# The last two routed chunks in two token halves, and a last layer norm in three groups without a negated mean

## The chip, the cores and the metric

The kernel runs on all 8 cores of one Trainium2 chip. Each core works on one sequence of 512 tokens and shares nothing with the others. The metric is the device time in microseconds (us) of the slowest core. The engines are named as in the profile: PE (TensorE, matrix multiplication), PEld (its weight loads), DVE (VectorE), ACT (ScalarE), POOL (GpSimd) and SP (SyncE, which issues most transfers).

## What is computed

The reference is a Mamba-2 style mixer (input layer norm, projection, causal convolution, chunked scan, gated output projection), then a mixture of experts. Only the second half and the end matter here, for a sequence of 512 tokens with 256 features:

```python
h = layernorm(x1)                                    # 512 x 256
comb = top-4 of softmax(h @ router_w.T), normalised  # 512 x 16
g = einsum('nh,ehi->eni', h, w_gate)                 # 16 experts, 176 hidden columns each
u = einsum('nh,ehi->eni', h, w_up)
y = einsum('eni,eih->enh', silu(g) * u, w_down)
routed = einsum('enh,ne->nh', y, comb)
shared = silu(h @ sh_gate) * (h @ sh_up) @ sh_down   # 704 hidden columns
ffn = routed + sigmoid(h @ sh_gate_w) * shared
out = x1 + (ffn - mean(ffn)) / sqrt(var(ffn) + 1e-5)
```

All is float32. A product is made of three passes with operands split into a high and a low part (fp32r): high*high, high*low and low*high.

## The kernel before

The hidden columns of the experts are cut into **chunks** of 128: chunks 0 to 5 are the shared expert, chunks 6 to 27 the routed ones (22 of them, `r = c - 6`). `STEPS` lists what is worked on: steps 0 to 11 are the shared chunks in two token halves of 256 tokens, steps 12 to 33 one routed chunk each over all 512 tokens. So the last two routed chunks, 26 and 27, are steps 32 and 33.

A step `s` goes through these stages, each named by its semaphore:

- `up(s)` on PE (L1088 to L1090): 12 matmuls, 6 for the gate into bank `p_g` (`g_filled`) and 6 for the up projection into bank `p_u` (`u_filled`).
- `silu_gate(s)` on ACT (L613, in place in PSUM).
- `hidden(s)` on DVE: the product with the routing weights `spread` (L999), then the product with the up projection (L1002).
- `hidden_high(s)` on ACT (L623): rounds to the high part, tile `seg_hi`. It may write a slot once `down` of the step that used it before is done; there are `H_SLOTS = 3` slots.
- `hidden_low(s)` on DVE (L1015): the low part, tile `seg_lo`.
- `down(s, qs)` on PE (L1395 to L1397): 3 matmuls for each quarter `q` of 128 tokens, added into that quarter's output bank (banks 6, 0, 5, 2 for q = 0 to 3).

The order of each engine is written out by hand and kept strictly; engines meet on semaphores. PE runs `down` two steps behind `up`, which hides the chain ACT, DVE, ACT, DVE between them. The last step has nothing behind it: after `up(33)` PE has only `down(31)` and `down(32)` of quarters 0 to 2 to do until `seg_lo` of step 33 is there.

The end of the kernel is the layer norm of the output banks. DVE takes statistics of each quarter (`final_stats`, L1060), aggregates two quarters at a time (`final_norm`, L1066), adds epsilon (`vef`, L1069) and negates the mean (`shiftf`, L1070). POOL raises `vef` to the power -0.5 (`rsf`, L458), ACT subtracts the mean from the bank (`centred_out`, stored in tile `x_norm`, L674), DVE multiplies by `rsf` and adds `x1` (L1082, tile `x_in`), and SP stores each quarter (L348) in the order 0, 1, 3, 2.

Of the kernel before, what the change touches and what calls it, by code (L numbers as in the profile page):

```python
# [12 lines left out]
LN_EPS = 1e-5  # L13
# [6 lines left out]
LAST_ORDER = (0, 1, 3, 2)  # L20
# [17 lines left out]
RAW_SLOTS, W_SLOTS, H_SLOTS, SPREAD_SLOTS = 3, 6, 3, 3  # L38
# [5 lines left out]
STEPS = [(c, half) for half in range(2) for c in range(SHARED_CHUNKS)] + [(c, None) for c in range(SHARED_CHUNKS, CHUNKS)]  # L44
FIRST_ROUTED = 2 * SHARED_CHUNKS

# [4 lines left out]
def last_step(c):  # L51

    return max(s for s, step in enumerate(STEPS) if step[0] == c)

# [43 lines left out]

def split_at(s):

    if s + SPLIT_AHEAD < W_SLOTS:
        return s + SPLIT_AHEAD
    c = STEPS[s + SPLIT_ROUTED_AHEAD][0] if s + SPLIT_ROUTED_AHEAD < len(STEPS) else 0
    return c if c >= W_SLOTS else None


def sandwich_kernel(nc, x, w_in, w_out, small_d, gates_w, moe_w, ident_d, causal_d, later_d, index_d, out):
# [44 lines left out]
    with whole:  # L152
# [85 lines left out]
        def slots(tensor, n):  # L238
            flat = tensor[:].rearrange("p a b -> p (a b)")
            return [flat[:, i * n:(i + 1) * n] for i in range(3)]  # L240
# [7 lines left out]
        centred_out = x_norm  # L248
        final = x_in
        stf = alloc("stf", [P, QS, 6]); mvf = alloc("mvf", [P, QS, 2])  # L250
        vef = alloc("vef", [P, QS]); rsf = alloc("rsf", [P, QS]); shiftf = alloc("shiftf", [P, QS])
# [46 lines left out]
        with nc.Block() as block:  # L298
            @block.sync
            def _(sp):  # L300
# [45 lines left out]
                for q in LAST_ORDER:  # L346
                    sp.wait_ge(sem("final_done"), LAST_ORDER.index(q) + 1)
                    sp.dma_start(out[tokens(q), :], final[:, q, :]).then_inc(sem("out_stored"), 16)  # L348
# [3 lines left out]
            def _(pool):  # L352
# [103 lines left out]
                for i in range(2):  # L456
                    pool.wait_ge(sem("vef_done"), i + 1)
                    nc.gpsimd.tensor_tensor(rsf[:, steps_of(i)], vef[:, steps_of(i)], power[:, 0:PAIR], ALU.pow).then_inc(sem("rsf_done"), 1)  # L458

            @block.scalar  # L460
            def _(act):
# [141 lines left out]
                def silu_gate(s):  # L603
                    c, half = STEPS[s]
                    b, cols = s % 2, columns(half)
                    act.wait_ge(sem("g_filled"), s + 1)
                    if s < FIRST_ROUTED:
                        if s >= 2:
                            act.wait_ge(sem("hidden_done"), s - 1)
                        rows = rows_of(s)  # L610
                        nc.scalar.activation(weighted[b][rows, cols], p_g[b][0:rows.stop - rows.start, cols], ACT.Silu).then_inc(sem("silu_g_done"), 1)  # L611
                    else:
                        nc.scalar.activation(p_g[b][:], p_g[b][:], ACT.Silu).then_inc(sem("silu_g_done"), 1)  # L613

                def hidden_high(s):
                    b, cols, rows = s % 2, columns(STEPS[s][1]), rows_of(s)
                    act.wait_ge(sem("hidden_done"), s + 1)
                    if s >= H_SLOTS:
                        act.wait_ge(sem("down_done"), s - H_SLOTS + 1)
                    else:  # L620

                        act.wait_ge(sem("cum_filled"), QS - 1)
                    nc.scalar.activation(h_hi[s % H_SLOTS][rows, cols], hidden_bank(s)[rows, cols], ACT.Copy).then_inc(sem("h_hi_done"), 1)  # L623
                    if split_at(s) is not None:
                        high_weights(split_at(s))
# [45 lines left out]

                for q in LAST_ORDER:
                    act.wait_ge(sem("shiftf_done"), q // PAIR + 1)
                    nc.scalar.activation(centred_out[:, q, :], out_cols(q), ACT.Identity, bias=shiftf[:, q:q + 1]).then_inc(sem("centred_out_done"), 1)  # L674

            @block.vector
            def _(dve):
# [311 lines left out]
                def hidden(s):  # L989
# [3 lines left out]
                    if c >= SHARED_CHUNKS:  # L993
# [5 lines left out]
                        nc.vector.tensor_tensor(weighted[b][:], p_g[b][:], spread[r % SPREAD_SLOTS][:], ALU.mult).then_inc(sem("weighted_done"), 1)  # L999
                        dve.wait_ge(sem("weighted_done"), r + 1)  # L1000
# [9 lines left out]
                def hidden_low(s):  # L1010
# [3 lines left out]
                    dst = h_hi[s % H_SLOTS][0:P - LAST_ROWS, cols] if is_half(s) else h_lo[s % H_SLOTS][:, cols]  # L1014
                    nc.vector.tensor_tensor(dst, hidden_bank(s)[rows, cols], f32(h_hi[s % H_SLOTS][rows, cols]), ALU.subtract).then_inc(sem("h_lo_done"), 1)  # L1015
# [27 lines left out]
                for s in range(EARLY, len(STEPS)):  # L1043
# [18 lines left out]
                def final_norm(i):  # L1062
                    dve.wait_ge(sem("stf_done"), (i + 1) * PAIR)
                    hold(dve)
                    for q in range(i * PAIR, (i + 1) * PAIR):
# [3 lines left out]
                    nc.vector.tensor_scalar(vef[:, steps_of(i)].unsqueeze(2), mvf[:, steps_of(i), 1:2], LN_EPS, None, ALU.add).then_inc(sem("vef_done"), 1)  # L1069
# [9 lines left out]
                for q in LAST_ORDER:  # L1079
                    dve.wait_ge(sem("rsf_done"), q // PAIR + 1)  # L1080
                    dve.wait_ge(sem("centred_out_done"), LAST_ORDER.index(q) + 1)
                    nc.vector.scalar_tensor_tensor(final[:, q, :], centred_out[:, q, :], rsf[:, q:q + 1], x1[:, q, :], ALU.mult, ALU.add).then_inc(sem("final_done"), 1)  # L1082

            @block.tensor
            def _(pe):
# [293 lines left out]
                def down(s, qs):  # L1379
# [4 lines left out]
                    hh, hl = h_hi[s % H_SLOTS][rows, :], h_lo[s % H_SLOTS][rows, :]  # L1384
                    pe.wait_ge(sem("h_lo_done"), s + 1)
                    for q in qs:
# [4 lines left out]
                        if is_half(s):  # L1391
                            nc.tensor.matmul(dst, h_hi[s % H_SLOTS][:, tokens(q)], w_hi[slot_of(c)][:, D_OFF:D_OFF + D_MODEL], start=False, stop=False, skip_group_check=True)
                            last = nc.tensor.matmul(dst, h_hi[s % H_SLOTS][:, tokens(q)], w_lo[slot_of(c)][:, D_OFF:D_OFF + D_MODEL], start=False, stop=True, skip_group_check=True)
# [3 lines left out]
                        last = nc.tensor.matmul(dst, hl[:, tokens(q)], hi, start=False, stop=(s in (EARLY - 1, FIRST_ROUTED - 1, len(STEPS) - 1)), skip_group_check=True)  # L1397
# [51 lines left out]
                last_up = len(STEPS) - 1  # L1449
                for s in range(len(STEPS)):  # L1450
# [8 lines left out]
                    if s >= 2 and s not in (EARLY, last_up):  # L1459
                        down_all(s - 2)  # L1460
# [3 lines left out]
                for q in range(QS - 1):  # L1464
                    down(last_up - 2, [q])
                    down(last_up - 1, [q])
                for q in range(QS - 1):
                    down(last_up, [q]).then_inc(sem("out_filled"), 1)
                q = QS - 1
                down(last_up - 2, [q])  # L1470
                down(last_up - 1, [q])
                down(last_up, [q]).then_inc(sem("out_filled"), 1)
# [44 lines left out]
```

## Time and profile before

| what | value |
|---|---|
| time, median of 3 runs | 180.8 us (180.58 to 181.5) |
| span of the profiled execution, slowest core | 179.0 us |
| spans of the 8 cores | 178.3 to 179.0 us |
| granted TensorE clock, the 8 cores | 0.991 to 0.998 |
| PE busy | 167.3 us, 93% of the span |
| DVE, ACT, POOL busy | 109.1, 90.7 and 85.4 us |
| DMA | 19.61 MB, mean 110 GB/s |

The span reaches from the first to the last instruction of one profiled execution; the median run is 1.8 us longer, and the profile gives no other time for its own execution. All times below are us from the start of that span. Matmuls are pipelined in the rows: a row's length is its latency, and the distance from one row's start to the next is what it costs PE. DVE and ACT rows overlap their neighbours a little for the same reason.

### The profile page before, as it was taken

How to read it: one execution, taken by the hardware profiler on the slowest of the kernel's cores; microseconds unless marked ns; L12 is line 12 of the kernel's file. 1: busy time of each engine (PE TensorE's matmuls, PEld its weight loads, DVE VectorE, ACT ScalarE, POOL GpSimd, SP SyncE). 2: the span in 40 equal slices, each digit the busy share in tenths (PEclk: the TensorE clock that was granted, in tenths of full speed). 3: DMA queues.
4: the chain of work that ended last, by engine and by line, in shares of the span. 5: the costliest groups of instructions: out<-in, count | busy, mean ns of one | idle time of the engine just before them, and what ended most of it. 6: DMA issues, size and time to landing. Idle time of an engine off the chain costs nothing.

```text
span 179.0 us, 2864 instructions; the slowest of 8 cores (178.3 to 179.0 us)
## 1 busy us (share of the span) xinstructions
PE 167.3 (93%) x1009; PEld 144.6 (81%) x1009; DVE 109.1 (61%) x247; ACT 90.7 (51%) x161; POOL 85.4 (48%) x80
## 2 busy tenths in 40 slices
PE   5999999996889999999999999999999999999960
PEld 4677767894879989978888888888888888888850
DVE  1459988977758459655457764444455545544473
ACT  3484999833824543582265464444444444443321
POOL 7385699866568400164345644444444444440011
PEclk9999999999999999999999999999999999999996
DMA  5881800003422410025858899577668799430003
GB/s 121 190 240 18 244 6 0 2 0 88 115 39 88 114 65 0 2 47 106 234 185 212 177 190 149 153 226 204 154 148 164 136 139 105 132 66 4 0 0 117
DMA packets 11215, 19.61 MB, mean 110 GB/s; under 512 B 1840, under 2 KB 4784, under 8 KB 11200
## 3 DMA queue, kind: packets, MB, share of 16 engines
q1 hardware_dynamic: 10768, 19.27, 47.4%
q10 hardware_dynamic: 432, 0.15, 0.4%
q8 instruction: 8, 0.13, 0.3%
q14 instruction: 7, 0.06, 0.1%
HBM read 18.86 MB, written 0.56 MB: 108 GB/s over the span
## 4 chain that ended last, share of the span: by engine, by line
PE 59%; DVE 11%; DMA 9%; ACT 6%; issue 6%; SPq 3%; POOL 2%; DVEq 1%; POOLq 1%; ACTq 0%
PE bank L1088 12%; PE bank L1090 12%; PE bank L1089 12%; PE bank L1395 6%; PE bank L1396 5%; PE bank L1397 5%; DMA win_raw<-in_W_in 5%; DMA win_raw<-in_moe 3%; PE bank L1284 3%; DVE bank L1002 2%; SPq L336 2%; DVE conv L730 1%; ACT conv L496 1%; DVE seg_lo L1015 1%; PE bank L1244 1%
## 5 line engine op out<-in xcount | busy, mean ns | idle before, releaser
L405 POOL TENSOR_TENSOR w_lo<-win_raw,w_hi 128x768 fp32r<-128x768 f32 x15 | 27.7, 1849 | 35.2 <-ACT w_hi L562 34.6
L623 ACT ACTIVATE seg_hi<-bank 128x512 fp32r<-128x512 f32 (+2 forms) x34 | 17.8, 523 | 43.6 <-DVE bank L1002 43.6
L405 POOL TENSOR_TENSOR win_lo<-win_raw,win_hi 128x768 fp32r<-128x768 f32 (+1 forms) x13 | 23.5, 1806 | 24.5 <-ACT win_hi L562 23.9
L1015 DVE TENSOR_TENSOR seg_lo<-bank,seg_hi 128x512 fp32r<-128x512 f32 (+1 forms) x32 | 19.4, 607 | 16.8 <-ACT seg_hi L623 16.5
L999 DVE TENSOR_TENSOR weighted<-bank,spread 128x512 f32<-128x512 f32 x22 | 15.2, 692 | 23.3 <-ACT bank L613 23.1
L1088 PE MATMUL bank<-xt_hi,win_hi 128*128 128x512 f32 (+1 forms) x76 | 28.2, 371 | 0.3
L1090 PE MATMUL bank<-xt_hi,win_lo 128*128 128x512 f32 (+1 forms) x76 | 27.7, 364 | 0.0
L1089 PE MATMUL bank<-xt_lo,win_hi 128*128 128x512 f32 (+1 forms) x76 | 27.7, 364 | 0.0
L1088 PE MATMUL bank<-xt_hi,w_hi 128*128 128x512 f32 (+1 forms) x70 | 25.4, 362 | 0.0
L1090 PE MATMUL bank<-xt_hi,w_lo 128*128 128x512 f32 (+1 forms) x70 | 25.1, 359 | 0.0
L1089 PE MATMUL bank<-xt_lo,w_hi 128*128 128x512 f32 (+1 forms) x70 | 25.1, 359 | 0.0
L1002 DVE TENSOR_TENSOR bank<-weighted,bank 128x512 f32<-128x512 f32 (+2 forms) x34 | 20.4, 601 | 5.9 <-ACT weighted L611 2.8
L613 ACT ACTIVATE bank<-bank 128x512 f32<-128x512 f32 x22 | 12.8, 584 | 11.8 <-PE bank L1090 11.8
L1395 PE MATMUL bank<-w_hi,seg_hi 128*128 128x256 f32 x60 | 17.0, 283 | 0.0
L1088 PEld LDWEIGHTS bank<-xt_hi,win_hi 128*128 128x128 f32 x76 | 14.3, 188 | 3.3 <-ACT b_tok L547 0.5
L1397 PE MATMUL bank<-w_hi,seg_lo 128*128 128x256 f32 x60 | 16.9, 282 | 0.0
L1396 PE MATMUL bank<-w_lo,seg_hi 128*128 128x256 f32 x60 | 16.9, 281 | 0.0
L1090 PEld LDWEIGHTS bank<-xt_hi,win_lo 128*128 128x128 f32 x76 | 14.3, 188 | 2.5
L1089 PEld LDWEIGHTS bank<-xt_lo,win_hi 128*128 128x128 f32 x76 | 14.3, 188 | 1.8
L1090 PEld LDWEIGHTS bank<-xt_hi,w_lo 128*128 128x128 f32 x70 | 13.2, 188 | 2.1
L1088 PEld LDWEIGHTS bank<-xt_hi,w_hi 128*128 128x128 f32 x70 | 13.2, 188 | 1.7
L1089 PEld LDWEIGHTS bank<-xt_lo,w_hi 128*128 128x128 f32 x70 | 13.2, 189 | 1.6
(207 smaller groups left out, 348.2 us busy)
## 6 DMA issues: line engine op xcount, KB each, us to landing
win_raw<-in_moe SPq DMA_DIRECT2D x27, 384.0 KB, 4.6
spread<-comb_scratch SPq DMA_DIRECT2D x7, 256.0 KB, 6.7
spread<-comb_scratch SPq DMA_DIRECT2D x4, 224.0 KB, 5.3
spread<-comb_scratch SPq DMA_DIRECT2D x4, 192.0 KB, 6.6
spread<-comb_scratch SPq DMA_DIRECT2D x4, 160.0 KB, 4.7
x_in<-in_x SPq DMA_DIRECT2D x2, 256.0 KB, 4.3
win_raw<-in_W_in SPq DMA_DIRECT2D x2, 256.0 KB, 7.5
win_raw<-in_W_in SPq DMA_DIRECT2D x1, 512.0 KB, 9.1
```

The lines of the kernel that those rows point to most:

```text
L405: nc.gpsimd.tensor_tensor(w_lo[slot_of(c)][:, w_cols(c)], raw[c % RAW_SLOTS][:, w_cols(c)], f32(w_hi[slot_of(c)][:, w_cols(c)]), ALU.subtr ...
L613: nc.scalar.activation(p_g[b][:], p_g[b][:], ACT.Silu).then_inc(sem("silu_g_done"), 1)
L623: nc.scalar.activation(h_hi[s % H_SLOTS][rows, cols], hidden_bank(s)[rows, cols], ACT.Copy).then_inc(sem("h_hi_done"), 1)
L999: nc.vector.tensor_tensor(weighted[b][:], p_g[b][:], spread[r % SPREAD_SLOTS][:], ALU.mult).then_inc(sem("weighted_done"), 1)
L1002: nc.vector.tensor_tensor(hidden_bank(s)[rows, cols], weighted[b][rows, cols], hidden_bank(s)[rows, cols], ALU.mult).then_inc(sem("hidden_ ...
L1015: nc.vector.tensor_tensor(dst, hidden_bank(s)[rows, cols], f32(h_hi[s % H_SLOTS][rows, cols]), ALU.subtract).then_inc(sem("h_lo_done"), 1)
L1088: nc.tensor.matmul(dst, lh, rh, start=start, stop=False)
L1089: nc.tensor.matmul(dst, lh, rl, start=False, stop=False)
L1090: return nc.tensor.matmul(dst, ll, rh, start=False, stop=stop)
L1395: nc.tensor.matmul(dst, hh[:, tokens(q)], hi, start=(s == (0, EARLY)[q // PAIR] and q % PAIR == 0), stop=False, skip_group_check=True)
L1396: nc.tensor.matmul(dst, hh[:, tokens(q)], lo, start=False, stop=False, skip_group_check=True)
L1397: last = nc.tensor.matmul(dst, hl[:, tokens(q)], hi, start=False, stop=(s in (EARLY - 1, FIRST_ROUTED - 1, len(STEPS) - 1)), skip_group_ch ...
```

## The change

Steps 32 and 33 (chunks 26 and 27 over all tokens) become four steps: 32 is chunk 26 and 33 is chunk 27 on tokens 0 to 255, 34 and 35 are the same chunks on tokens 256 to 511. `LAST_WHOLE` is 31. The columns of `silu_gate`, `hidden` and `hidden_low` are halved for these steps, `H_SLOTS` is 4, and steps 34 and 35 use the slots of 32 and 33 (`h_slot`). PE's order from step 32 on is written out anew. The last layer norm goes by `FINAL_GROUPS`: quarters 0 and 1 together, then 2, then 3. ACT makes `below_mean = mean - x` straight from the aggregated mean, so that the negated mean is gone, and DVE subtracts in the other sense (`reverse1`). The finish of quarter 0 stands ahead of the statistics of quarter 3 on DVE, and the stores go 0, 1, 2, 3.

```diff
-LAST_ORDER = (0, 1, 3, 2)
+FINAL_GROUPS = (slice(0, PAIR), slice(PAIR, QS - 1), slice(QS - 1, QS))
-RAW_SLOTS, W_SLOTS, H_SLOTS, SPREAD_SLOTS = 3, 6, 3, 3
+RAW_SLOTS, W_SLOTS, H_SLOTS, SPREAD_SLOTS = 3, 6, 4, 3
...
+def h_slot(s):
+
+    return (s if s < LAST_HALVES[1][0] else s - 2) % H_SLOTS
...
-                    nc.scalar.activation(centred_out[:, q, :], out_cols(q), ACT.Identity, bias=shiftf[:, q:q + 1]).then_inc(sem("centred_out_done"), 1)
+                for q in range(QS):
+                    act.wait_ge(sem("mvf_done"), final_group(q) + 1)
+                    nc.scalar.activation(below_mean[:, q, :], out_cols(q), ACT.Identity, bias=mvf[:, q, 0:1], scale=-1.0).then_inc(sem("below_mean_done"), 1)
...
-                    nc.vector.tensor_scalar(shiftf[:, steps_of(i)].unsqueeze(2), mvf[:, steps_of(i), 0:1], -1.0, None, ALU.mult).then_inc(sem("shiftf_done"), 1)
...
+                def finish(q):
+                    dve.wait_ge(sem("rsf_done"), final_group(q) + 1)
+                    dve.wait_ge(sem("below_mean_done"), q + 1)
+                    nc.vector.scalar_tensor_tensor(final[:, q, :], below_mean[:, q, :], rsf[:, q:q + 1], x1[:, q, :], ALU.mult, ALU.subtract, reverse1=True).then_inc(sem("final_done"), 1)
...
+                hidden(LAST_HALVES[1][1])
                 final_stats(0)
+                hidden_low(LAST_HALVES[1][1])
                 final_stats(1)
                 final_norm(0)
                 final_stats(2)
-                final_stats(3)
                 final_norm(1)
                 dve.wait_ge(sem("settled"), QS)
...
+                finish(0)
+                final_stats(3)
+                final_norm(2)
+                finish(1)
+                finish(2)
+                finish(3)
...
+                first, second = range(PAIR), range(PAIR, QS)
+                up(LAST_HALVES[0][0])
+                down(LAST_WHOLE - 1, first)
+                up(LAST_HALVES[0][1])
+                down(LAST_WHOLE, first)
+                up(LAST_HALVES[1][0])
+                down(LAST_HALVES[0][0], first)
+                up(LAST_HALVES[1][1])
+                for q in first:
+                    down(LAST_HALVES[0][1], [q]).then_inc(sem("out_filled"), 1)
+                for q in second:
+                    down(LAST_WHOLE - 1, [q])
+                    down(LAST_WHOLE, [q])
+                    down(LAST_HALVES[1][0], [q])
+                    down(LAST_HALVES[1][1], [q]).then_inc(sem("out_filled"), 1)
```

**PE, last downs.** In PE's order before, the last matmul of `up(33)` is followed by 18 matmuls of `down(31)` and `down(32)`; these are the last rows of those, the first wait on step 33's `seg_lo`, and what stands behind it (a row is line, operation, output and inputs, output shape, semaphores waited for):

```order
L1395 MATMUL bank5<-w_hi2,seg_hi 128x256 [waits h_lo_done]
L1396 MATMUL bank5<-w_lo2,seg_hi 128x256
L1397 MATMUL bank5<-w_hi2,seg_lo 128x256
L1395 MATMUL bank6<-win_hi,seg_hi 128x256 [waits h_lo_done]
L1396 MATMUL bank6<-win_lo,seg_hi 128x256
L1397 MATMUL bank6<-win_hi,seg_lo 128x256
L1395 MATMUL bank0<-win_hi,seg_hi 128x256 [waits h_lo_done]
```

In PE's order now, behind the last matmul of `up(35)` stand the two first quarters with step 33, and 9 matmuls of quarter 2 ahead of its own last step:

```order
L1109 MATMUL bank3<-xt_hi,win_lo 128x256
L1414 MATMUL bank6<-win_hi,seg_hi 128x256 [waits h_lo_done]
L1415 MATMUL bank6<-win_lo,seg_hi 128x256
L1416 MATMUL bank6<-win_hi,seg_lo 128x256
L1414 MATMUL bank0<-win_hi,seg_hi 128x256 [waits h_lo_done]
L1415 MATMUL bank0<-win_lo,seg_hi 128x256
L1416 MATMUL bank0<-win_hi,seg_lo 128x256
L1414 MATMUL bank5<-w_hi0,seg_hi 128x256 [waits h_lo_done]
```

So banks 6 and 0 (quarters 0 and 1) are now complete 3 and 6 matmuls behind the last `up` instead of 21 and 24. The last step's `seg_lo` is first needed 15 matmuls behind the last `up` (6 and 9) instead of 18, and it is made by a half-width chain.

**DVE, the last layer norm.** In DVE's order before, both statistics of a pair stand together, and all four finishes stand at the end:

```order
L1060 BN_STATS stf<-bank5 128x6 [waits out_filled]
L1060 BN_STATS stf<-bank2 128x6 [waits out_filled]
L1066 BN_AGGR mvf<-stf 128x2 [waits stf_done]
L1066 BN_AGGR mvf<-stf 128x2
L1069 TENSOR_SCALAR vef<-mvf 128x2 [waits mvf_done]
L1070 TENSOR_SCALAR shiftf<-mvf 128x2
L1082 SCALAR_TENSOR_TENSOR x_in<-x_norm,rsf,x1 128x256 [waits centred_out_done,rsf_done,settled]
L1082 SCALAR_TENSOR_TENSOR x_in<-x_norm,rsf,x1 128x256 [waits centred_out_done,rsf_done] x3
```

In DVE's order now, the first finish stands between the third and the fourth quarter's statistics, and the last hidden product's low part stands between the first two statistics:

```order
L1071 BN_STATS stf<-bank6 128x6 [waits out_filled]
L1026 TENSOR_TENSOR seg_lo<-bank3,seg_hi 128x256 [waits h_hi_done]
L1071 BN_STATS stf<-bank0 128x6 [waits out_filled]
L1078 BN_AGGR mvf<-stf 128x2 [waits stf_done]
L1078 BN_AGGR mvf<-stf 128x2
L1081 TENSOR_SCALAR vef<-mvf 128x2 [waits mvf_done]
L1071 BN_STATS stf<-bank5 128x6 [waits out_filled]
L1078 BN_AGGR mvf<-stf 128x2 [waits stf_done]
L1081 TENSOR_SCALAR vef<-mvf 128x1 [waits mvf_done]
L1086 SCALAR_TENSOR_TENSOR x_in<-x_norm,rsf,x1 128x256 [waits below_mean_done,rsf_done,settled]
L1071 BN_STATS stf<-bank2 128x6 [waits out_filled]
L1078 BN_AGGR mvf<-stf 128x2 [waits stf_done]
```

One aggregation, one epsilon of one column and three finishes stand behind the last statistics now, where two aggregations, epsilon, the negated mean and four finishes stood. POOL has one more power instruction: one of two columns and two of one column.

## Rows read from the trace of the kernel before

**Rows 1.** Page, part 2: granted TensorE clock in 40 slices, tenths.
```profile
PEclk9999999999999999999999999999999999999996
```

**Rows 2.** Timeline, PE: start us, length us, line, output and inputs, shape.
```profile
161.46 0.40 PE L1088 MATMUL bank<-xt_hi,w_hi 128*128 128x512 f32 x1
...
168.25 0.40 PE L1090 MATMUL bank<-xt_hi,win_lo 128*128 128x512 f32 x1
...
168.48 0.28 PE L1395 MATMUL bank<-w_hi,seg_hi 128*128 128x256 f32 x1
...
170.51 0.28 PE L1397 MATMUL bank<-w_hi,seg_lo 128*128 128x256 f32 x1
170.85 0.19 PEld L1395 LDWEIGHTS bank<-win_hi,seg_hi 128*128 128x128 f32 x1 [0.27 <-DVE seg_lo L1015]
...
172.97 0.27 PE L1397 MATMUL bank<-win_hi,seg_lo 128*128 128x256 f32 x1
```

**Rows 3.** Timeline, PE, a half-width step of the shared expert, six matmuls apart.
```profile
62.11 0.28 PE L1088 MATMUL bank<-xt_hi,win_hi 128*128 128x256 f32 x1
...
62.82 0.28 PE L1395 MATMUL bank<-win_hi,seg_hi 128*128 128x256 f32 x1
```

**Rows 4.** Timeline, step 33's chain on DVE and ACT.
```profile
168.75 0.70 DVE L1002 TENSOR_TENSOR bank<-weighted,bank 128x512 f32<-128x512 f32 x1 [0.17 <-PE bank L1090]
169.48 0.60 ACT L623 ACTIVATE seg_hi<-bank 128x512 fp32r<-128x512 f32 x1 [1.62 <-DVE bank L1002]
170.11 0.69 DVE L1015 TENSOR_TENSOR seg_lo<-bank,seg_hi 128x512 fp32r<-128x512 f32 x1 [0.67 <-ACT seg_hi L623]
```

**Rows 5.** Lines by form, 60 to 110 us, half-width: busy us, mean ns | idle.
```profile
L1002 DVE TENSOR_TENSOR bank<-weighted,bank 128x256 f32<-128x256 f32 x7 | 3.0, 425 | 2.2 <-ACT weighted L611 2.1
...
L623 ACT ACTIVATE seg_hi<-bank 128x256 fp32r<-128x256 f32 x7 | 2.7, 385 | 6.4 <-DVE bank L1002 6.4
L611 ACT ACTIVATE weighted<-bank 128x256 f32<-128x256 f32 x7 | 2.6, 374 | 0.5 <-PE bank L1090 0.5
```

**Rows 6.** Timeline, DVE, the last layer norm.
```profile
171.51 0.78 DVE L1060 BATCH_NORM_STATS2 stf<-bank 128x6 f32<-128x256 f32 x2 [0.71 <-PE bank L1397]
...
173.28 0.43 DVE L1060 BATCH_NORM_STATS2 stf<-bank 128x6 f32<-128x256 f32 x1
...
173.86 0.25 DVE L1066 BATCH_NORM_AGGREGATE mvf<-stf 128x2 f32<-128x6 f32 x2
174.14 0.17 DVE L1069 TENSOR_SCALAR vef<-mvf 128x2 f32<-128x2 f32 x1
...
174.68 0.48 DVE L1082 SCALAR_TENSOR_TENSOR x_in<-x_norm,rsf,x 128x256 f32<-128x256 f32 x1
...
175.35 0.48 DVE L1082 SCALAR_TENSOR_TENSOR x_in<-x_norm,rsf,x 128x256 f32<-128x256 f32 x1 [0.19 <-POOL rsf L458]
...
175.75 0.48 DVE L1082 SCALAR_TENSOR_TENSOR x_in<-x_norm,rsf,x 128x256 f32<-128x256 f32 x1
```

**Rows 7.** Timeline, POOL, the two powers of the last layer norm.
```profile
172.97 0.69 POOL L458 TENSOR_TENSOR rsf<-vef,power 128x2 f32<-128x2 f32 x1 [12.88 <-DVE vef L1069]
174.39 0.92 POOL L458 TENSOR_TENSOR rsf<-vef,power 128x2 f32<-128x2 f32 x1 [0.73 <-DVE vef L1069]
```

**Rows 8.** Lines by form, POOL, whole span: a small subtraction.
```profile
L433 POOL TENSOR_TENSOR rw_both<-rw_raw,rw_both 128x36 fp32r<-128x36 f32 x1 | 0.3, 272 | 0.0
```

**Rows 9.** Timeline, POOL and DVE near 54 us.
```profile
52.95 1.83 POOL L405 TENSOR_TENSOR win_lo<-win_raw,win_hi 128x768 fp32r<-128x768 f32 x1
...
54.12 0.68 DVE L844 SCALAR_TENSOR_TENSOR ve<-sse,mv 128x2 f32<-128x2 f32 x1
```

**Rows 10.** Timeline, SP: the issue of the four stores.
```profile
174.79 1.89 SPq L348 DMA_DIRECT2D out<-x_in  x4
```

**Rows 11.** Source line L348: from issue to landing of a store.
```profile
DMA to landing us min/median/max: 2.3/2.4/2.6
```

**Rows 12.** DMA issues of 156 to 158 us, the last spread load: size, us to landing.
```profile
spread<-comb_scratch SPq DMA_DIRECT2D x1, 256.0 KB, 4.9
```

More of the change, by code:

```diff
@@ L53, in last_step, with final_group @@
     return max(s for s, step in enumerate(STEPS) if step[0] == c)
+def final_group(q):
+    return next(i for i, qs in enumerate(FINAL_GROUPS) if q < qs.stop)
 def is_half(s):
@@ L239, in slots @@
             flat = tensor[:].rearrange("p a b -> p (a b)")
-            return [flat[:, i * n:(i + 1) * n] for i in range(3)]
+            return [flat[:, i * n:(i + 1) * n] for i in range(flat.shape[1] // n)]
         w_hi += slots(win_hi, W_COLS)
@@ L455, in _ @@
                     low_weights(c)
-                for i in range(2):
+                for i, qs in enumerate(FINAL_GROUPS):
                     pool.wait_ge(sem("vef_done"), i + 1)
-                    nc.gpsimd.tensor_tensor(rsf[:, steps_of(i)], vef[:, steps_of(i)], power[:, 0:PAIR], ALU.pow).then_inc(sem("rsf_done"), 1)
+                    nc.gpsimd.tensor_tensor(rsf[:, qs], vef[:, qs], power[:, 0:qs.stop - qs.start], ALU.pow).then_inc(sem("rsf_done"), 1)
             @block.scalar
@@ L612, in silu_gate @@
                     else:
-                        nc.scalar.activation(p_g[b][:], p_g[b][:], ACT.Silu).then_inc(sem("silu_g_done"), 1)
+                        nc.scalar.activation(p_g[b][:, cols], p_g[b][:, cols], ACT.Silu).then_inc(sem("silu_g_done"), 1)
                 def hidden_high(s):
@@ L1042, in _ @@
                 gated_after = {FIRST_ROUTED - 1: 0, FIRST_ROUTED: 1}
-                for s in range(EARLY, len(STEPS)):
+                for s in range(EARLY, LAST_HALVES[1][1]):
                     if s in before:
@@ L1062, in final_norm @@
                 def final_norm(i):
-                    dve.wait_ge(sem("stf_done"), (i + 1) * PAIR)
+                    qs = FINAL_GROUPS[i]
+                    dve.wait_ge(sem("stf_done"), qs.stop)
                     hold(dve)
-                    for q in range(i * PAIR, (i + 1) * PAIR):
+                    for q in range(qs.start, qs.stop):
                         last = nc.vector.bn_aggr(mvf[:, q, :], stf[:, q, :])
@@ L1396, in down @@
                         nc.tensor.matmul(dst, hh[:, tokens(q)], lo, start=False, stop=False, skip_group_check=True)
-                        last = nc.tensor.matmul(dst, hl[:, tokens(q)], hi, start=False, stop=(s in (EARLY - 1, FIRST_ROUTED - 1, len(STEPS) - 1)), skip_group_check=True)
+                        last = nc.tensor.matmul(dst, hl[:, tokens(q)], hi, start=False, stop=(s in (EARLY - 1, FIRST_ROUTED - 1, LAST_HALVES[q // PAIR][1])), skip_group_check=True)
                     return last
@@ L1447, in down_all @@
                     down(s, range(QS) if half is None else range(half * PAIR, (half + 1) * PAIR)).then_inc(sem("down_done"), 1)
-                last_up = len(STEPS) - 1
-                for s in range(len(STEPS)):
+                for s in range(LAST_WHOLE + 1):
                     if s == EARLY:
@@ L1458, in _ @@
                         turn_x2(1)
-                    if s >= 2 and s not in (EARLY, last_up):
+                    if s >= 2 and s != EARLY:
                         down_all(s - 2)
```

51 lines of the change are left out of this document (19 added, 32 removed).

## The prediction

> **What bounds the kernel now.** I read the clock first, then the end of PE's timeline, then the chain behind it, and the stores last. The granted clock is full in every slice but the last, which holds no matmuls to speak of [rows 1], so every matmul row may be used as it stands. From 161.46 PE goes through the last two chunks without a gap until 170.51; there it waits for step 33's `seg_lo`, starts again at 170.85 and ends at 172.97 + 0.27 = 173.24 [rows 2]. The reader is to see that this is PE's only wait in the stretch that the change rewrites: 0.34 us from one start to the next where 0.12 is usual, so 0.22 lost. Behind PE stands the layer norm on DVE and POOL. The fourth quarter's statistics start at 173.28, aggregation at 173.86, epsilon at 174.14 [rows 6]; the second power runs from 174.39 to 175.31 [rows 7]; two finishes wait for it, at 175.35 and 175.75, and the last ends at 176.23 [rows 6]. The four stores are issued from 174.79 to 176.68 [rows 10], each lands 2.3 to 2.6 us after its issue [rows 11], and the span ends at 179.0. So the time is PE until 173.24, then a serial tail of 5.8 us. What the change can give is the wait and what it takes out of the tail.
>
> **PE's work.** A `down` matmul costs (170.51 - 168.48) / 17 = 0.119 [rows 2]. From the first `up` matmul of step 32 at 161.46 to the last of step 33 at 168.25 there are 23 distances of 512 columns and 12 of `down`: (6.79 - 12 x 0.119) / 23 = 0.233 [rows 2]. A half-width `up` matmul costs (62.82 - 62.11) / 6 = 0.118 [rows 3]. The change turns 24 matmuls into 48: 48 x 0.118 = 5.66 against 24 x 0.233 = 5.60, so the split costs 0.06 on PE. The 48 `down` matmuls from 161.46 on stay 48. Without a wait the last one starts at 161.46 + 5.66 + 47 x 0.119 = 172.71, and with the few hundredths that rounding leaves, 172.73; it ends at 173.01. PE gains 0.23, the wait and a hundredth.
>
> **Is there a wait?** The half-width chain has 0.374 for silu, 0.385 for the high part and 0.425 for a DVE product [rows 5]; I take 0.42 for the other two DVE operations. From one to the next of DVE and ACT it takes 0.03 (168.75 + 0.70 to 169.48; 169.48 + 0.60 = 170.08 to 170.11), and 0.05 from `seg_lo` to PE (170.80 to 170.85) [rows 2, 4]. In step 35 the sixth gate matmul starts at 161.46 + 41 x 0.118 + 18 x 0.119 = 168.44 and ends at 168.72. Then silu runs to 169.12, first product to 169.57, second product 169.60 to 170.03 (its `up` bank is complete at 169.43, and 0.10 later it could start, so it doesn't wait), high part 170.06 to 170.44, low part 170.47 to 170.89, PE could take it at 170.94. PE comes to it at 161.46 + 48 x 0.118 + 33 x 0.119 = 171.05. So no wait, with a slack of only 0.11. The statistics of quarter 0, put ahead of the low part on DVE, need bank 6, complete at 169.78, and run from 169.96 to 170.39, while the high part is made: they are hidden. The other half steps have over 1 us of slack: they are 2.13 us apart on PE, with 1.27 us of DVE and 0.76 of ACT work each.
>
> **The tail.** Distances from rows 6: 0.15 from the end of statistics to aggregation (173.71 to 173.86), 0.25 for two aggregations, 0.17 for one (an estimate, as long as the small operation behind it), 0.03 to epsilon, 0.17 for that, 0.08 to POOL (174.31 to 174.39, rows 7), 0.69 for an undisturbed power, 0.04 from there to a finish, and 0.40 from one finish to the next. Quarter 1's statistics: 170.86 to 171.29; aggregation to 171.69; epsilon to 171.89; first power 171.97 to 172.66. Quarter 2's statistics 171.80 to 172.22 (bank 5 is complete at 171.58), epsilon to 172.74, second power from 172.82. The finish of quarter 0 starts at 172.70, so the fourth statistics can't start before 173.10; bank 2 is complete at 173.01 and reaches DVE 0.04 to 0.10 later: 173.09, say, against 173.28: 0.19 earlier. Then 0.43 + 0.15 + 0.17 + 0.03 + 0.17 + 0.08: the third power starts at 174.12 against 174.39, 0.08 more for the aggregation that is gone. The finishes of quarters 1 and 2 run meanwhile, from 173.95 and 174.35. The last finish follows the power alone, where two did before: 0.40 more. With a power of 0.92 as at 174.39 [rows 7] it starts at 175.08 and ends at 175.56, against 176.23: **0.67 us** gained (0.19 + 0.08 + 0.40). The negated mean cost nothing here: POOL's power starts ahead of its end, and ACT's work is done long before the power is.
>
> The one unknown is the power on one column. It isn't over 0.92. From below, a subtraction of 36 columns takes 0.27 [rows 8], so a short POOL operation can be that short. But the last finish can't start before 174.74, one distance behind the one before it: 0.34 earlier than above. So the gain lies between 0.67 and 1.01. The two powers of two columns differ (0.69 and 0.92) although they are alike, so part of the 0.92 is disturbance by the finishes beside it, which are fewer but still there now; I take the middle, **0.84 us**. The stores are issued when their quarter is done; SP is free long before the last one, and I leave its landing as it is (0.1 less, perhaps, with no other store 0.4 us ahead of it). The median is 1.8 us above the span, and I take the same distance: 180.8 - 0.84 = **180.0 us**.
>
> **Row against rule.** At 54.12 a small DVE operation with both inputs in SBUF takes 0.68 us and ends at 54.80, two hundredths behind POOL's subtraction, which ends at 54.78 [rows 9]: it was held until POOL was done. The Trainium skill (SBUF — State Buffer, "Who interferes with whom") says that such a DVE instruction and a GpSimd instruction that reads SBUF exclude each other for the whole instruction; by that, the trace agrees at 54 us. At 174.39 it doesn't hold for the whole length: the finish at 174.68 has both inputs in SBUF, lies inside the power and takes the usual 0.48 [rows 6, 7].
>
> **Rivals.** (1) *The lock bites.* The third power, ready at 174.12, finds the finish of quarter 1 running. If it waits for both finishes it starts at 174.75, ends at 175.44, and the last finish ends at 175.96; if it gets in between and holds the second back, the end is much the same. Gain 0.3: 180.5 us. For it: 54.12. Against it: 174.68, the same two operations. The rule just named gives this one. (2) *The tail gives it back.* The fourth statistics stand behind the finish of quarter 0, and this behind the first power; if that power is disturbed too (0.92), all moves 0.23 later, and with a wait on PE of 0.2 to 0.3 nothing is left but 0.2: 180.6 to 180.8. (3) *More than counted.* Both unknowns fall well and the last store, alone, lands 0.1 to 0.2 earlier: 179.5 to 179.7. (4) *Slower: PE waits for the last low part.* On DVE the low part of step 35 now stands behind quarter 0's statistics, which wait for PE, and PE needs it 0.11 us after it is done. Beyond these 0.11, every further microsecond comes straight on top, since quarters 2 and 3, two powers and the stores are all behind it. From 0.95 us late the kernel is slower than before, from 1.9 us by over 0.5%; 3 us would give 182.9. Late enough would be a chain held by its routing weights: the last spread tile is needed at 164.9 now instead of about 167.9. Against it: that load is issued between 156 and 158 and lands within 4.9 us [rows 12], which leaves 2 us, and PE needs step 33's product only at 167.9, another 2 us later. (5) *It doesn't do what it says*: the PE wait stays as 0.3 us in another place; that is in (2).
>
> **How the numbers follow.** My forecast (179.6 to 180.4) 0.64, the lock 0.12, giving it back 0.10, more than counted 0.06, slower 0.08. Faster by over 0.5% means under 179.9; about what a measurement of this kernel can tell from no change is those 0.5%. The forecast lies just above that line, so nearly half of its 0.64 falls below it, 0.32, with the 0.06: faster 0.38. The rest of it, the lock and the giving back are the same: 0.54. Slower 0.08. The range runs from 179.5, the best sum and a little scatter of the runs (0.9 us between the three of before), to 180.8, where rival (2) ends.
>
> **What would show it.** No PE wait over 0.2 us from 161 us on; the last matmul ending 0.2 to 0.3 earlier; `seg_lo` of the last half done at 170.9; the first statistics ahead of it; the third power starting at 174.1 with a length between 0.4 and 0.92; one finish behind it; the last store issued at 175.6 or a little before. Wrong would be: a power over 1 us or starting over 0.3 us late (the lock), a wait on PE at the third quarter's last step, or spread tiles landing late.

## The result, and the profile after

The changed kernel takes 180.08 us in the median of 5 runs (179.71 to 180.6), the one before 180.8 (180.58 to 181.5, 5 runs too). The ratio is 0.9955 with a 95% interval of 0.9936 to 0.9974: 0.8 us less, between 0.5 and 1.2. The median before was forecast to fall to 180.0. Whether the gain passes the 0.5% that the forecast drew its line at can't be told from these runs.

The whole time scatters by as much as the change is worth, so most of what follows is read from a shorter piece. **The tail** is the time from the start of step 31's second hidden product on DVE (L1002 before, L1013 after), the last thing that the change leaves alone, to the end of the last finish. On the 8 cores of one profiled execution each:

| kernel | start of step 31's product | tail |
|---|---|---|
| before | 159.71 to 160.80 | 15.93 to 15.94 |
| after | 159.35 to 161.00 | 15.17 to 15.21 |

The start of the piece moves by over a microsecond from core to core, its length by 0.01 to 0.04. The tail is **0.75 us** shorter, within 0.02 on every core. One core of after stands apart with 15.21; it is taken up with the power below. The rows of after below are those of its slowest core, which reaches step 31 late: its span is 178.8 us against 179.0, though its tail is 0.75 shorter. To compare with rows of before, subtract 0.60 from its times (160.90 - 160.30).

DVE's timeline after, from step 31's product (start us, length us, line, output and inputs, shape, and in brackets the idle time before it and its cause):

```profile
160.90 0.70 DVE L1013 TENSOR_TENSOR bank<-weighted,bank 128x512 f32<-128x512 f32 x1 [0.16 <-PE bank L1109]
...
170.26 0.43 DVE L1013 TENSOR_TENSOR bank<-weighted,bank 128x256 f32<-128x256 f32 x1
170.60 0.42 DVE L1071 BATCH_NORM_STATS2 stf<-bank 128x6 f32<-128x256 f32 x1
171.14 0.42 DVE L1026 TENSOR_TENSOR seg_lo<-bank,seg_hi 128x256 fp32r<-128x256 f32 x1
...
173.38 0.48 DVE L1086 SCALAR_TENSOR_TENSOR x_in<-x_norm,rsf,x 128x256 f32<-128x256 f32 x1
173.78 0.42 DVE L1071 BATCH_NORM_STATS2 stf<-bank 128x6 f32<-128x256 f32 x1
...
174.66 1.42 DVE L1086 SCALAR_TENSOR_TENSOR x_in<-x_norm,rsf,x 128x256 f32<-128x256 f32 x3
```

The statistics of quarter 0 lie in the gap in which ACT makes the high part; the fourth statistics start at 173.78, which is 173.18 in the time of [rows 6], against 173.28 there; the last finish ends at 174.66 + 1.42 = 176.08, which is 175.48 against 176.23.

POOL's powers after; the last two are of one column:

```profile
172.58 0.69 POOL L469 TENSOR_TENSOR rsf<-vef,power 128x2 f32<-128x2 f32 x1 [11.89 <-DVE vef L1081]
173.43 0.84 POOL L469 TENSOR_TENSOR rsf<-vef,power 128x1 f32<-128x1 f32 x1 [0.16 <-DVE vef L1081]
174.80 0.76 POOL L469 TENSOR_TENSOR rsf<-vef,power 128x1 f32<-128x1 f32 x1 [0.53 <-DVE vef L1081]
```

Against [rows 7]: the power that the end waits for starts at 174.80, or 174.20 in the time of before, against 174.39; it takes 0.76 instead of 0.92; and the last finish follows it alone.

PE's timeline after, at the place where the last low part is first needed, and its end:

```profile
171.46 0.19 PEld L1416 LDWEIGHTS bank<-w_hi,seg_lo 128*128 128x128 f32 x1
171.57 0.28 PE L1416 MATMUL bank<-w_hi,seg_lo 128*128 128x256 f32 x1
171.62 0.19 PEld L1414 LDWEIGHTS bank<-win_hi,seg_hi 128*128 128x128 f32 x1
171.69 0.32 PE L1414 MATMUL bank<-win_hi,seg_hi 128*128 128x256 f32 x1
171.85 0.28 PE L1415 MATMUL bank<-win_lo,seg_hi 128*128 128x256 f32 x1
...
173.40 0.28 PE L1416 MATMUL bank<-win_hi,seg_lo 128*128 128x256 f32 x1
```

And before, the two matmuls that follow 170.51 in [rows 2]:

```profile
170.86 0.38 PE L1395 MATMUL bank<-win_hi,seg_hi 128*128 128x256 f32 x1
171.08 0.28 PE L1396 MATMUL bank<-win_lo,seg_hi 128*128 128x256 f32 x1
```

Two steps from start to start usually take 0.24. Before, they took 0.35 and 0.22, so the wait cost 0.33 in all and not only the 0.22 that the first step shows; after, they take 0.12 and 0.16, so 0.04 is left of it. PE ends at 173.68, or 173.08 against 173.24, so only 0.16 to 0.17 of these 0.29 arrives there. The rest, 0.12, is what the split costs on PE. These distances are the same within 0.02 on all 8 cores.

The stores after, their landing (source line L359):

```profile
DMA to landing us min/median/max: 1.8/2.0/2.3
```

They land in 1.8 to 2.3 us instead of 2.3 to 2.6 [rows 11], but from the end of the last finish to the end of the span it is 178.8 - 176.08 = 2.72 us against 179.0 - 176.23 = 2.77. This is one core of each. Over the 8 cores the distance is 2.25 to 2.88 before (mean 2.62) and 2.14 to 2.72 after (mean 2.35). So the stores may have given some 0.1 to 0.3 us on top of the tail, but cores of one execution differ by more than that, and with one execution of each kernel it is not shown.

### The profile page after: what moved, and what is told of

The parts are those of the page before. It is cut to its first block, busy times and chain, and to the rows that moved or that the text cites. A ratio compares the mean times of both kernels' runs of the same rounds, so it can differ in the third digit from the quotient of the medians.

```text
span 178.8 us, 2929 instructions; the slowest of 8 cores (176.7 to 178.8 us)
## 1 busy us (share of the span) xinstructions
PE 166.6 (93%) x1033; PEld 145.6 (81%) x1033; DVE 110.4 (62%) x252; ACT 91.3 (51%) x165; POOL 85.9 (48%) x81
## 4 chain that ended last, share of the span: by engine, by line
PE 59%; DVE 12%; DMA 9%; ACT 7%; issue 6%; SPq 3%; POOL 2%; POOLq 0%; DVEq 0%; ACTq 0%
PE bank L1107 12%; PE bank L1109 12%; PE bank L1108 11%; PE bank L1414 5%; PE bank L1415 5%; PE bank L1416 5%; DMA win_raw<-in_W_in 5%; DMA win_raw<-in_moe 3%; PE bank L1303 3%; SPq L347 2%; DVE bank L1013 2%; DVE conv L741 1%; ACT conv L507 1%; PE bank L1263 1%; POOL w_lo L416 1%
## 5 line engine op out<-in xcount | busy, mean ns | idle before, releaser
L1010 DVE TENSOR_TENSOR weighted<-bank,spread 128x512 f32<-128x512 f32 (+1 forms) x24 | 15.5, 647 | 22.4 <-ACT bank L624 22.2
L1107 PE MATMUL bank<-xt_hi,win_hi 128*128 128x512 f32 (+1 forms) x80 | 28.9, 361 | 0.4 <-DVE bank L1013 0.3
L1109 PE MATMUL bank<-xt_hi,win_lo 128*128 128x512 f32 (+1 forms) x80 | 28.4, 355 | 0.0
L1109 PE MATMUL bank<-xt_hi,w_lo 128*128 128x512 f32 (+1 forms) x74 | 25.8, 349 | 0.0
L1108 PE MATMUL bank<-xt_lo,w_hi 128*128 128x512 f32 (+1 forms) x74 | 25.8, 349 | 0.0
L1013 DVE TENSOR_TENSOR bank<-weighted,bank 128x512 f32<-128x512 f32 (+2 forms) x36 | 20.8, 577 | 5.7 <-ACT weighted L622 2.8
L624 ACT ACTIVATE bank<-bank 128x512 f32<-128x512 f32 (+1 forms) x24 | 13.2, 548 | 11.0 <-PE bank L1109 11.0
L1108 PEld LDWEIGHTS bank<-xt_lo,win_hi 128*128 128x128 f32 x80 | 15.1, 188 | 1.7
L1109 PEld LDWEIGHTS bank<-xt_hi,w_lo 128*128 128x128 f32 x74 | 13.9, 188 | 1.9
L1107 PEld LDWEIGHTS bank<-xt_hi,w_hi 128*128 128x128 f32 x74 | 13.9, 188 | 1.6
L1108 PEld LDWEIGHTS bank<-xt_lo,w_hi 128*128 128x128 f32 x74 | 13.9, 188 | 1.5
```

Source lines behind the costliest of these rows:

```text
L624: nc.scalar.activation(p_g[b][:, cols], p_g[b][:, cols], ACT.Silu).then_inc(sem("silu_g_done"), 1)
L1010: nc.vector.tensor_tensor(weighted[b][:, cols], p_g[b][:, cols], spread[r % SPREAD_SLOTS][:, cols], ALU.mult).then_inc(sem("weighted_done" ...
L1013: nc.vector.tensor_tensor(hidden_bank(s)[rows, cols], weighted[b][rows, cols], hidden_bank(s)[rows, cols], ALU.mult).then_inc(sem("hidden_ ...
L1107: nc.tensor.matmul(dst, lh, rh, start=start, stop=False)
L1108: nc.tensor.matmul(dst, lh, rl, start=False, stop=False)
L1109: return nc.tensor.matmul(dst, ll, rh, start=False, stop=stop)
```

## Experiments

My theory after the result: the 0.75 us come from both parts together, and neither gives most of them alone. The halves complete the first two banks and move PE's end; the new order of the norm turns this into fewer operations behind the last power. The rivals were that one part carries it, that the finish put ahead of the fourth statistics holds them back, and that the power's length is chance. Each tail below is the range over the 8 cores of one execution, and times "in the time of before" are made by matching the start of step 31's product. The diffs are shortened. Three of these kernels ran six or ten times, and their whole time is given; the others ran once, and only their tails are read.

### The halves alone

```diff
-                    act.wait_ge(sem("mvf_done"), final_group(q) + 1)
-                    nc.scalar.activation(below_mean[:, q, :], out_cols(q), ACT.Identity, bias=mvf[:, q, 0:1], scale=-1.0).then_inc(sem("below_mean_done"), 1)
+                    act.wait_ge(sem("shiftf_done"), q // PAIR + 1)
+                    nc.scalar.activation(centred_out[:, q, :], out_cols(q), ACT.Identity, bias=shiftf[:, q:q + 1]).then_inc(sem("centred_out_done"), 1)
...
+                hidden_low(LAST_HALVES[1][1])
                 final_stats(0)
-                hidden_low(LAST_HALVES[1][1])
                 final_stats(1)
                 final_norm(0)
                 final_stats(2)
+                final_stats(3)
                 final_norm(1)
```

This is against the changed kernel; the finishes go back to the end too, and step 35's low part stands ahead of quarter 0's statistics.

> Only the token halves and PE's new order; the last layer norm as in the kernel before (two pairs, negated mean, stores 0, 1, 3, 2). I measure the tail: from the start of step 31's second hidden product on DVE to the end of the last finish, 15.93 to 15.94 us before on all 8 cores, 15.17 to 15.21 after. If the parts simply add, the halves give PE's wait, 0.13 to 0.2 us: tail 15.75 to 15.80, time 0.1% less, not to be told from before. If the halves were what matters (rival), the tail is 15.2 to 15.3.

Measured: tail 15.74 to 15.77, 0.18 less than before; time 0.9989 of before (0.9975 to 1.0003), not to be told from it. The halves alone give 0.18 of 0.75. PE's wait is nearly gone here too, and its end stands where it does in the changed kernel. The first power starts 0.66 earlier than before (171.95 - 159.95 = 12.00 us behind step 31's product instead of 172.97 - 160.30 = 12.67), but nothing that sets the end waits for it. The second still has two columns and takes 0.92, and two finishes follow it. The low part starts 0.88 behind step 35's second product whether quarter 0's statistics stand ahead of it or not, so these are hidden, as forecast.

```profile
172.76 0.43 DVE L1067 BATCH_NORM_STATS2 stf<-bank 128x6 f32<-128x256 f32 x1 [0.49 <-PE bank L1406]
...
174.83 0.88 DVE L1091 SCALAR_TENSOR_TENSOR x_in<-x_norm,rsf,x 128x256 f32<-128x256 f32 x2 [0.19 <-POOL rsf L465]
```

### The new layer norm alone

```diff
                 final_stats(2)
-                final_stats(3)
                 final_norm(1)
                 dve.wait_ge(sem("settled"), QS)
...
+                finish(0)
+                final_stats(3)
+                final_norm(2)
+                finish(1)
+                finish(2)
+                finish(3)
```

This is against the kernel before; the groups of the powers, ACT's subtraction and the order of the stores are those of the changed kernel.

> Only the new last layer norm (three groups, no negated mean, first finish ahead of the fourth statistics); chunks 26 and 27 whole as before. If the parts add, the norm gives the other 0.55 to 0.62 us: tail 15.3 to 15.4. My theory is that they do not: with whole chunks the first two banks come late, so the first power ends at 173.66 as before, the finish of quarter 0 waits for it on DVE with the fourth statistics queued behind, these start at 174.17 instead of 173.28, and the last finish ends at 176.46 instead of 176.23: tail 16.16, 0.2 us longer than before.

Measured: tail 16.17 to 16.22, **0.24 longer** than before; time 1.0022 of before (1.0005 to 1.004). The sum of the two parts is +0.06, and together they give -0.75. PE's last matmul of this kernel starts at 173.05 and the fourth statistics come only 1.2 us later:

```profile
173.85 0.48 DVE L1079 SCALAR_TENSOR_TENSOR x_in<-x_norm,rsf,x 128x256 f32<-128x256 f32 x1
174.25 0.43 DVE L1064 BATCH_NORM_STATS2 stf<-bank 128x6 f32<-128x256 f32 x1
```

With whole chunks the first two banks are complete 1.8 and 1.4 us before PE's end (171.19 + 0.28 and 171.55 + 0.28 against 173.24, in the kernel before), and the first power ends behind it, at 173.66. DVE then does one long serial chain, and everything put ahead of the fourth statistics delays the end. With halves they are complete 3.3 and 2.9 us before PE's end, and the same operations fill the time in which PE works on quarters 2 and 3.

### The new layer norm alone, first finish behind

```diff
-                finish(0)
                 final_stats(3)
                 final_norm(2)
+                finish(0)
```

This is against the run above.

> Chunks whole as before, the new last layer norm, but with the finish of quarter 0 behind the last epsilon. It tells what of the norm alone is lost by its place in the order: fourth statistics at 173.66 (behind the second epsilon), third power ready at 174.68, finishes at 174.54, 174.94, 175.34 and 175.74, end 176.22: tail 15.93, as before. If the groups cost something by themselves the tail is over 16.1 as I expect of the norm alone.

Measured: tail 15.93 to 15.95, as before. So the loss of the run above is the place of that finish, and the groups are worth nothing with whole chunks in either order.

### The changed kernel, first finish behind

The same edit on the changed kernel.

> The changed kernel with the finish of quarter 0 behind the last epsilon instead of ahead of the fourth statistics. If the fourth statistics wait for PE rather than for that finish, they start 0.00 to 0.06 us earlier, and the four finishes stand in a row 0.40 apart, so that the last starts 1.2 us behind the first and not at the power's end: tail 15.38 to 15.44, 0.2 to 0.26 longer than the changed kernel's 15.18. If instead the finish of quarter 0 had held the statistics back, as I had it in my working, the tail shrinks or stays.

Measured: tail 15.43 to 15.46, 0.27 longer than after. The fourth statistics wait for PE:

```profile
174.17 0.43 DVE L1071 BATCH_NORM_STATS2 stf<-bank 128x6 f32<-128x256 f32 x1 [0.44 <-PE bank L1416]
...
175.06 1.67 DVE L1086 SCALAR_TENSOR_TENSOR x_in<-x_norm,rsf,x 128x256 f32<-128x256 f32 x4
```

This core has its step 31 product at 161.28: the statistics stand 174.17 - 161.28 = 12.89 us behind it, and in the changed kernel 173.78 - 160.90 = 12.88. So the finish ahead of them did not hold them back in the changed kernel, though only just: it starts at 173.38, and the next operation could start 0.40 behind it, at 173.78. Putting the finish ahead costs nothing where PE is at least as late, and takes one finish of 0.40 from the end, of which 0.27 counts because the power then is the later one.

The tails of the six kernels so far (us):

| | layer norm of before | new, first finish behind | new, first finish ahead |
|---|---|---|---|
| chunks whole | 15.93 to 15.94 | 15.93 to 15.95 | 16.17 to 16.22 |
| chunks in halves | 15.74 to 15.77 | 15.43 to 15.46 | 15.17 to 15.21 |

### How much room the last low part has

```diff
                 final_stats(0)
+                for i in range(2):
+                    nc.vector.bn_stats(spare[:, i, :], out_cols(0))
                 hidden_low(LAST_HALVES[1][1])
```

This is against the changed kernel, as are the three runs that follow.

> The changed kernel with two more statistics of bank 6 (into a tile that nobody reads) on DVE ahead of step 35's low part. They fill the gap there and make the low part 0.53 us later (start 0.53 behind where it is). My theory: PE has under 0.1 us of slack at that point, waits about 0.45, and everything behind moves with it: tail 15.65 to 15.7. Rival: the powers and finishes set the end and the low part has room: tail 15.2.

Measured: tail 15.61 to 15.64, 0.44 longer than after. The two extra statistics moved the low part by 0.46 and not 0.53 (they stand 0.34 apart, not 0.42), and 0.44 of these came out at the end: the room is 0.02 us, which is no more than the scatter of these tails. PE's two steps at that place are 0.49 and 0.23 here. The forecast of 15.65 to 15.7 missed by that smaller shift.

```profile
169.88 0.43 DVE L1014 TENSOR_TENSOR bank<-weighted,bank 128x256 f32<-128x256 f32 x1
...
170.56 0.74 DVE L1092 BATCH_NORM_STATS2 spare<-bank 128x6 f32<-128x256 f32 x2
171.22 0.41 DVE L1027 TENSOR_TENSOR seg_lo<-bank,seg_hi 128x256 fp32r<-128x256 f32 x1
```

The low part starts 1.34 us behind step 35's second product here and 0.88 behind it in the changed kernel (170.26 to 171.14).

### The power alone

```diff
                 final_norm(2)
+                dve.wait_ge(sem("rsf_done"), 3)
                 finish(1)
```

> The changed kernel with the finish of quarter 1 held until the third power is done, so that no finish runs beside that power. Theory: a finish on DVE keeps POOL's power from starting for its first 0.33 us, and the power itself takes 0.69 us on two columns and 0.56 on one (173.38 + 0.33 + 0.56 = 174.27 and 174.66 + 0.33 + 0.56 = 175.55 as measured; before, 174.29 + 0.33 + 0.69 = 175.31 as measured). Then the third power's row is 0.56 here instead of 0.76, and the tail is 0.6 longer (15.78), as three finishes follow the power. Rival: a power on one column costs as much as on two and varies by itself: 0.69 to 0.76.

Measured: the third power takes 0.55 on all 8 cores, the second still 0.84 on seven of them; tail 15.74 to 15.79.

```profile
173.14 0.48 DVE L1086 SCALAR_TENSOR_TENSOR x_in<-x_norm,rsf,x 128x256 f32<-128x256 f32 x1
...
173.19 0.84 POOL L469 TENSOR_TENSOR rsf<-vef,power 128x1 f32<-128x1 f32 x1 [0.16 <-DVE vef L1081]
174.56 0.55 POOL L469 TENSOR_TENSOR rsf<-vef,power 128x1 f32<-128x1 f32 x1 [0.53 <-DVE vef L1081]
```

The length is no chance: alone it is 0.55, and in the run with the first finish behind, where none runs beside the second power, that one takes 0.55 on all cores. Where a finish has started 0.05 before it, it is 0.84 on seven cores of eight. On one core of eight in each of five kernels with this order (core 2 of the changed kernel, whose tail is 15.21) it is 0.55 all the same, and there the finish is the longer one, by 0.03:

```profile
172.92 0.51 DVE L1086 SCALAR_TENSOR_TENSOR x_in<-x_norm,rsf,x 128x256 f32<-128x256 f32 x1
172.96 0.55 POOL L469 TENSOR_TENSOR rsf<-vef,power 128x1 f32<-128x1 f32 x1 [0.16 <-DVE vef L1081]
```

The fourth statistics then start 0.03 later too. Why that core goes the other way is open.

In the kernel before, two finishes stand beside the second power of [rows 7], the first of them from 0.10 ahead of it and the second 0.40 behind the first:

```profile
174.29 0.88 DVE L1082 SCALAR_TENSOR_TENSOR x_in<-x_norm,rsf,x 128x256 f32<-128x256 f32 x2
```

So its 0.92 has 0.23 of the same hold in it, over the 0.69 of a power of two columns by itself.

### The third power on two columns

```diff
-        vef = alloc("vef", [P, QS]); rsf = alloc("rsf", [P, QS])
+        vef = alloc("vef", [P, QS + 1]); rsf = alloc("rsf", [P, QS + 1])
...
+                nc.gpsimd.memset(vef[:, QS:QS + 1], 1.0)
...
+                    if i == 2:
+                        qs = slice(QS - 1, QS + 1)
```

> The changed kernel with the third power on two columns (the second one is a spare column set to 1 at the start). If one column less is what shortened it, its row is 0.89 us here instead of 0.76 and the tail 15.31. If the length does not hang on the columns, 0.76 and 15.18.

Measured: 0.91, tail 15.32 to 15.35. One column less is worth 0.15 us on the power and 0.14 at the end.

```profile
173.97 0.88 DVE L1089 SCALAR_TENSOR_TENSOR x_in<-x_norm,rsf,x 128x256 f32<-128x256 f32 x2
...
174.11 0.91 POOL L472 TENSOR_TENSOR rsf<-vef,power 128x2 f32<-128x2 f32 x1 [0.53 <-DVE vef L1084]
```

### The mean subtracted in place, in PSUM

```diff
-                    nc.scalar.activation(below_mean[:, q, :], out_cols(q), ACT.Identity, bias=mvf[:, q, 0:1], scale=-1.0).then_inc(sem("below_mean_done"), 1)
+                    nc.scalar.activation(out_cols(q), out_cols(q), ACT.Identity, bias=mvf[:, q, 0:1], scale=-1.0).then_inc(sem("below_mean_done"), 1)
...
-                    nc.vector.scalar_tensor_tensor(final[:, q, :], below_mean[:, q, :], rsf[:, q:q + 1], x1[:, q, :], ALU.mult, ALU.subtract, reverse1=True).then_inc(sem("final_done"), 1)
+                    nc.vector.scalar_tensor_tensor(final[:, q, :], out_cols(q), rsf[:, q:q + 1], x1[:, q, :], ALU.mult, ALU.subtract, reverse1=True).then_inc(sem("final_done"), 1)
```

> The changed kernel with mean - x written back into the output bank in PSUM by ACT instead of into SBUF, so that a finish has one input in SBUF (x1) and one in PSUM. If two SBUF inputs are what keeps POOL waiting, the second and third power take 0.56 us each, the third ends at 175.36 instead of 175.56 (in the profiled core's time), and the last finish starts 0.80 behind that of quarter 1, 0.14 earlier: tail 15.04. If the input's place is not what matters, the powers stay 0.84 and 0.76 and the tail 15.18. Whole time: 0.1 us less than the changed kernel or the same, not to be told apart by the clock on the wall.

Measured: tail 15.02 to 15.03, 0.16 shorter than after and 0.91 shorter than before; time 179.87 us, 0.9954 of before (0.9939 to 0.9968). By the tail it is the fastest of all; by the whole time it can't be told from the changed kernel. From the end of the last finish to the end of the span it has 2.35 to 2.88 us on its cores, mean 2.70, so the stores' part alone can hide a gain of this size.

```profile
172.60 0.48 DVE L1085 SCALAR_TENSOR_TENSOR x_in<-bank,rsf,x 128x256 f32<-128x256 f32 x1
...
172.65 0.55 POOL L468 TENSOR_TENSOR rsf<-vef,power 128x1 f32<-128x1 f32 x1 [0.16 <-DVE vef L1080]
174.02 0.55 POOL L468 TENSOR_TENSOR rsf<-vef,power 128x1 f32<-128x1 f32 x1 [0.82 <-DVE vef L1080]
```

Again a finish starts 0.05 before the second power, but it has one input in SBUF instead of two, and both powers take 0.55 to 0.56 on all 8 cores, as if alone. The last finish now waits for the one before it on DVE and no longer for POOL.

## Why the prediction came out as it did

The range, the direction and the order of events were right. Of the terms of the sum, PE's gain was mis-sized, and with it the start of the fourth statistics; the length of the power and the agreement of the whole time came out by luck.

- **PE.** Forecast to wait no more and to end 0.23 earlier; it still waits 0.04 and ended 0.16 earlier. The split was mis-sized: 48 half-width matmuls cost (173.40 - 162.06 - 0.04 - 47 x 0.119) / 48 = 0.119 each and not 0.118, where 162.06 is the start of step 32's first. That is 0.12 for the split and not 0.06. The wait before was misread, 0.22 for 0.33. My words "the wait and a hundredth" don't fit my own numbers: 0.22 less the 0.06 of the split is 0.16. The timeline gave 0.23 only because the whole wait was in it; that 0.16 is what was measured is chance, as two errors meet.
- **The slack.** Forecast 0.11 between the last low part and PE; there was none, as 0.04 of a wait stayed and the run with two more statistics showed 0.02 of room. I had counted to the start of the matmul. The wait stands at its weight load, as the bracket of [rows 2] says, and a load starts about 0.11 before its matmul (171.46 and 171.57). The chain was late besides: the sixth gate matmul of step 35 ends at 169.09 + 0.28 - 0.60 = 168.77 and not 168.72, the low part starts at 170.54 and not 170.47. That the place was tight, and that a delay there comes straight on top, held (0.44 of 0.46).
- **The fourth statistics.** This is the term of the sum that was furthest off: forecast 0.19 earlier, measured 0.10. I had them bound by the finish ahead of them and by PE alike. They wait for PE: its end came 0.07 later than forecast, and they start 0.10 behind it, the upper end of the 0.04 to 0.10 that I had. With the halves alone they start 0.04 behind the same end of PE; what the new order adds there is open, and it isn't the finish, as they stand no earlier without it.
- **The third power.** Its start was forecast at 174.12 and measured at 174.20. For its length I had bounds and took a middle that came to 0.75; that it is 0.76 is luck. I had reasoned that fewer finishes stand beside it. But two stand beside it in either kernel, and the hold of the finish that starts just before it is nearly the same: 0.92 - 0.69 = 0.23 before, 0.76 - 0.55 = 0.21 after. What shortened it is the one column less, 0.15, which I had no price for.
- **The finishes.** 0.40 for the one that no longer follows the power: as forecast. The sum is 0.19 (power starts earlier) + 0.16 (0.92 to 0.76) + 0.40 = 0.75, where I had 0.27 + 0.17 + 0.40 = 0.84.
- **The whole time.** It fell by 0.8 us, as forecast, but between 0.5 and 1.2, and the tail gave 0.75 of it. The stores, which I left as they were, did so on the profiled core (2.72 against 2.77) and not in the mean of the cores; so the agreement of 0.8 with 0.84 bears out nothing, and the 0.1 to 0.2 of rival (3) is neither shown nor excluded.
- **The rivals.** The lock is real: it was in the 0.92 of [rows 7] already. My case against it, the finish at 174.68, is the second of two; the first starts at 174.29 and is the one that holds the power. But it lasts a part of the finish only, the second of two was not waited for, and the power held no finish back but for the 0.03 on one core. Waiting for both finishes, as rival (1) had it, did not occur. The giving back did not happen in this kernel, but the statistics behind the finish, and this behind the first power, is just what the layer norm alone does (+0.24); only the halves keep it away. The slower case did not occur, and the late spread tile in it was not tried. That the negated mean cost nothing was not tried by itself, but it can be bounded: from epsilon's start to the power's end it takes 174.14 to 175.31, 1.17 us, before, and 173.88 to 175.02, 1.14 us, in the run with the third power on two columns, which has no negated mean.

The forecast spoke of one wait removed and of a shorter tail as terms that add. The single runs show that they don't: +0.24 and -0.18 apart, -0.75 together. With the first finish behind it is 0.00 and -0.18 apart, -0.48 together. The forecast came near because it was worked out as one timeline of the changed kernel and not as a sum of two edits.

## What to carry to other kernels

Work a change at the end of a kernel out as a timeline of the new order, and find for each operation which of two arrivals is the later: an operation put ahead is free only where it fills a wait. Here splitting the last work by output rows paid because the consumer was reordered with it, and of the two parts one looked nearly useless and the other harmful when it was tried alone. Where the whole time scatters by as much as the change is worth, measure from a point that the change leaves alone: here a piece of 15 us repeats within 0.01 to 0.05 us on the 8 cores of an execution, while the runs scatter by 0.9. What lies behind the piece, here the stores, is then not measured.

## What the runs showed of the hardware

- **A finish on DVE with both inputs in SBUF that starts 0.05 to 0.14 us ahead of a power on POOL makes the power longer, as if it could not run for the first 0.33 to 0.36 us of the finish.** That figure is worked out from the lengths of the rows. Before: 174.29 + 0.33 + 0.69 = 175.31. After: 173.38 + 0.34 + 0.55 = 174.27 and 174.66 + 0.35 + 0.55 = 175.56. With two columns: 173.97 + 0.36 + 0.69 = 175.02. With one input in PSUM there is none of it (0.55). On one core of eight the power goes first and the finish takes 0.03 longer. The Trainium skill (SBUF — State Buffer, "Who interferes with whom") says that a DVE instruction with at most one SBUF input, outside the 2-port modes, does not contend with GpSimd: by that, the trace agrees. It also says that whoever comes second is blocked for the whole instruction; here a finish's row is 0.48 long and the power goes on earlier, and the next finish, 0.40 behind the first and inside the power, isn't delayed. The measurement decides.
- **A wait on PE costs more than the step to the waiting matmul shows.** With 256 columns and a usual step of 0.12, the step behind it was 0.22 before and 0.23 with two more statistics, where the waiting steps were 0.35 and 0.49. Why is open.
- **The power costs by the column:** 0.55 us for one column, 0.69 for two, with 128 partitions each and no finish beside it.
- **Statistics of 256 columns from PSUM** stand 0.34 us apart when two follow each other (170.22 and 170.56 with two more statistics), with rows of 0.42.
